# A mixture-of-experts and attention block on one core: weight chunks loaded ahead of the tile pairs, earlier gathers, reciprocal roots seeded by ScalarE, and one last sum on ScalarE and GpSimd

**Trace summary.** One profiled execution on the slowest core, in us unless ns is written; L12 is line 12 of the kernel. 1 busy time (PEld: TensorE's weight loads), 2 busy tenths in 40 slices (PEclk: granted clock), 3 DMA queues, 4 the chain that ended last, 5 costly groups with the idle time before them and its releaser, 6 DMA issues.

```text
span 1288.6 us, 20561 instructions
## 1 busy us (share of the span) xinstructions
PE 1126.2 (87%) x6368; PEld 974.7 (76%) x6368; DVE 872.6 (68%) x1930; ACT 719.2 (56%) x1463; POOL 355.0 (28%) x427
## 2 busy tenths in 40 slices
PE   4657995788898999999999999999999999858884
PEld 3547984577776787888888888888888787658874
DVE  6645536767676777878777778787777777643336
ACT  3335632465556676767676767676766565424441
POOL 2610038702001355320144330124001133323450
PEclk9978997989899999999999999999999999978897
DMA  4457443301001892580245470011000012732425
GB/s 156 167 168 215 148 115 106 83 2 33 1 1 55 264 325 74 169 311 1 87 155 181 151 239 1 9 33 50 1 1 1 2 66 105 267 119 80 123 72 196
DMA packets 63833, 139.48 MB, mean 108 GB/s; under 512 B 12010, under 2 KB 47468, under 8 KB 62576
## 3 DMA queue, kind: packets, MB, share of 16 engines
q1 hardware_dynamic: 56672, 119.26, 28.5%
q0 software_dynamic: 7056, 18.91, 4.3%
HBM read 102.45 MB, written 73.82 MB: 137 GB/s over the span
## 4 chain that ended last, share of the span: by engine, by line
PE 69%; issue 9%; DVE 9%; SPq 4%; ACT 3%; DMA 3%; POOL 3%; another core or an unknown queue 1%; POOLq 0%; DVEq 0%; ACTq 0%
PE bank L1390 14%; PE bank L1392 13%; PE bank L1391 13%; PE bank L1621 8%; PE bank L1629 4%; PE bank L1630 4%; PE bank L1631 4%; PE bank L1646 2%; PE bank L1647 2%; PE bank L1648 2%; POOL xs_dram L502 2%; SPq L391 1%; SPq L381 1%; DMA work<-xs_dram 1%; PE bank L1401 1%
## 5 line engine op out<-in xcount | busy, mean ns | idle before, releaser
L1390 PE MATMUL bank<-R 128*128 128x512 f32 (+2 forms) x1056 | 411.6, 390 | 56.7 <-ACT work L811 23.7
L1391 PE MATMUL bank<-R 128*128 128x512 f32 (+2 forms) x1056 | 388.6, 368 | 0.0
L1392 PE MATMUL bank<-R 128*128 128x512 f32 (+2 forms) x1056 | 388.6, 368 | 0.0
L1390 PEld LDWEIGHTS bank<-R 128*128 128x128 f32 x1056 | 211.3, 200 | 94.0 <-ACT work L811 27.9
L1392 PEld LDWEIGHTS bank<-R 128*128 128x128 f32 x1056 | 211.8, 201 | 29.6
L1391 PEld LDWEIGHTS bank<-R 128*128 128x128 f32 x1056 | 212.4, 201 | 22.9
L811 ACT ACTIVATE work<-bank,soft 128x512 f32<-128x512 f32 x256 | 175.3, 689 | 76.0 <-DVE soft L1214 71.8
L1214 DVE TENSOR_REDUCE soft<-bank 128x1 f32<-128x512 f32 x256 | 174.4, 690 | 63.7 <-PE bank L1392 62.0
L1207 DVE SCALAR_TENSOR_TENSOR R<-bank,bias,R 128x512 fp32r<-128x512 f32 x192 | 143.7, 748 | 79.9 <-ACT R L805 72.7
L822 ACT ACTIVATE R<-bank 128x512 fp32r<-128x512 f32 x256 | 139.4, 598 | 66.6 <-PE bank L1621 64.9
L1227 DVE TENSOR_TENSOR R<-bank,R 128x512 fp32r<-128x512 f32 x256 | 167.8, 679 | 4.8 <-ACT R L822 2.5
(11 more groups left out here) (135 smaller groups left out, 1598.2 us busy)
## 6 DMA issues: line engine op xcount, KB each, us to landing
xs_dram<-in_empty SPq DMA_DIRECT2D x16, 2184.5 KB, 11.5
work<-in_ffn_w SPq DMA_DIRECT2D x34, 384.0 KB, 4.6
w_dram<-work SPq DMA_DIRECT2D x16, 768.0 KB, 4.0
R<-w_dram SPq DMA_DIRECT2D x16, 768.0 KB
work<-in_codes SPq DMA_DIRECT2D x64, 128.0 KB
work<-in_scales SPq DMA_DIRECT2D x256, 32.0 KB
work<-xs_dram SPq DMA_DIRECT2D x48, 128.5 KB
work<-xs_dram SPq DMA_DIRECT2D x48, 128.0 KB
```

The source lines that it names most:

```text
L1390: nc.tensor.matmul(out, ah, bh, start=(i == 0 and first), stop=False)
L1391: nc.tensor.matmul(out, ah, bl, start=False, stop=False)
L1392: last = nc.tensor.matmul(out, al, bh, start=False, stop=(i == n - 1))
```

**Old kernel.**

| what | value |
|---|---|
| median of 3 runs | 1286.08 us (1281.34 to 1288.15) |
| the profiled execution, its own time | 1290.35 us |
| span of its trace | 1288.6 us |
| TensorE matmul busy | 1126.2 us (87%) |
| VectorE busy | 872.6 us (68%) |
| ScalarE busy | 719.2 us (56%) |
| GpSimd busy | 355.0 us (28%) |
| mean granted TensorE clock | 0.946 of full speed |

**Computes.**

```python
x = x + 0.5 * ffn(layernorm(x))
x = x + attn(layernorm(x))      # q, k, v, o weights are FP4-grid codes times block scales
x = x + 0.5 * ffn(layernorm(x))

def ffn(h):                     # flat: 2048 tokens, 16 experts, top 2
    probs = softmax(flat @ router_w.T)
    w, idx = top_k(probs, 2); w = w / w.sum(-1)
    shared = (silu(flat @ shared_gate_w) * (flat @ shared_up_w)) @ shared_down_w
    routed[token] += w * ((silu(xs @ gate_w[e]) * (xs @ up_w[e])) @ down_w[e])
    return shared + routed
```

**Modification.**

- All 18 chunks are loaded and split before the first tile pair: SyncE issues them ahead of the tile loads, and ScalarE and VectorE split them between the steps of the routing and of the first shared products. No split is left within the pairs.
- SyncE issues the first four attention weight parts within the tile loads (at pairs 14, 16, 18, 20) instead of behind the last stores. GpSimd starts the gather of batch 0 as soon as all results are stored, ahead of the high and low halves of these parts, and the gather of batch 1 after two further parts instead of five. The first half of batch 1's sum moves ahead of attention on VectorE, the others one unit forward.
- The reciprocal root of a layer norm was 12 small VectorE operations from an integer seed with three Newton steps; now VectorE adds epsilon (`variance`), ScalarE computes Ln and Exp, and VectorE makes one Newton step. The first batch before attention keeps the old form (now called `root`). In attention, the statistics of a batch are moved one unit forward or split between two units. The table of ScalarE's functions that is loaded ahead is the one that holds both Ln and Exp.
- In routing, `choose` of a batch comes ahead of the statistics of a later one. The fill of the rows behind the experts' own is issued between the two halves of the last batch's scatter.
- At the end of the program, batch 1's last sum leaves VectorE: ScalarE multiplies the gathered rows by their weights (eight activations into `yw`) and GpSimd adds them to `X` (two additions of 128x1024). Batch 1's two output stores are issued last.
- `y_last` uses the semaphores of `x_in`, and `words` shares one with `toff`.

```diff
-PRE_CHUNKS = 9
-WITH_PAIR = (2, 2, 1, 1, 1, 1, 1)
-CHUNK_AT = {2: 9, 3: 10, 4: 11, 6: 12, 8: 13, 10: 14, 12: 15, 14: 16, 15: 17}
...
 RES_F = 16 * (NR // (2 * RESULTS))
 STORE_AT = 11
+PART_AT = {14: 0, 16: 1, 18: 2, 20: 3}
...
 BEHIND = {56: ("L1", 0), 58: ("R1", 0), 60: ("L1", 1), 61: ("R1", 1)}
-COMBINE = {0: ((1, 0), (1, 1)), 3: ((2, 0),), 4: ((2, 1),), 7: ((3, 0),), 8: ((3, 1),)}
-STATS = {1: ("a", 1), 5: ("a", 2), 9: ("a", 3), 53: ("1", 0), 57: ("1", 1)}
+COMBINE = {0: (1, 1), 2: (2, 0), 3: (2, 1), 6: (3, 0), 7: (3, 1)}
+STATS = {0: ("a", 1), 4: ("a", 2), 8: ("a", 3), 53: ("1", 0), 57: ("1", 1)}
 STATS_END = {60: ("1", 2)}
 CHOOSE = {58: 0, 61: 1}
+RSTD = {u + 1: x for u, x in list(STATS.items()) + list(STATS_END.items())}
...
         sp.wait_ge(s["r_ev"], p + 1)
         sp.dma_start(m.y_tiles[2 * p * P:(2 * p + 2) * P, :].rearrange("(j p) d -> p j d", p=P),
                      m.dnb[:, p % RESULTS].rearrange("p (j d) -> p j d", j=2)).then_inc(m.put[p % RESULTS], 16)
+    def part(n):
+        b = n % 4
+        wait(sp, s["wprep"], n - 3)
+        if n == 0:
+            sp.wait_ge(s["w_lo"], NCHUNK)
+        sp.dma_start(m.raw[:, 0, b, :], t["codes"][n]).then_inc(m.raw_in[b], 16)
+        for k in range(4):
+            sp.dma_start(m.raw[32 * k:32 * k + 32, 1, b, :], t["scales"][n:n + 1, k, :].broadcast_to([32, PART]))\
+                .then_inc(m.raw_in[b], 16)
     def tile_loads(f):
         sp.wait_ge(s[f"toff{f}"], 1)
...
                 m.toff[0:1, i0:i0 + group], engines=[SP_ENGINE], min_val=0, max_val=XROWS - P)
             i0 += group
             for i, v in enumerate(at, i0 - group):
-                if f == 0 and i in CHUNK_AT:
-                    chunk(CHUNK_AT[i])
                 if i >= NT:
                     sp.wait_ge(s["r_xt"], NPAIR * f + i // 2 - NT // 2 + 1)
                     if f == 1:
...
                 sp.dma_start(m.rows[:, i % NT, 0:width], m.xs_dram[f][bass.ds(v, P), :]).then_inc(m.xs_in[i // 2 % (NT // 2)], 16)
                 if f == 0 and i % 2 and i // 2 >= STORE_AT:
                     store(i // 2 - STORE_AT)
+                    if i // 2 in PART_AT:
+                        part(PART_AT[i // 2])
         if f == 0:
             for p in range(NPAIR - STORE_AT, NPAIR):
                 store(p)
...
         sp.wait_ge(s["pre_mul"], 2 * (e + 1))
         sp.dma_start(m.w_dram[e], m.pre_w.rearrange("p l n -> p (l n)")).then_inc(s["pre_out"], 16)
-    for c in range(STAGES, PRE_CHUNKS):
+    for c in range(STAGES, NCHUNK):
         chunk(c)
     tile_loads(0)
-    for n in range(PARTS_G):
+    for n in range(4, PARTS_G):
         part(n)
     for n in range(PARTS_G, PARTS_G + HG):
...
         sp.wait_ge(sem, RES_F)
     for b in range(B):
         y_loads(b)
-    for b in range(B):
+    for b in (0, 2, 3, 1):
         out_v = t["out"][b * S:(b + 1) * S, :].rearrange("(p t) d -> p t d", p=P)
         for h in range(2):
-            sp.wait_ge(s["comb1"], 2 * b + h + 1)
+            if b == 1:
+                sp.wait_ge(s["comb1p"], 1)
+            else:
+                sp.wait_ge(s["comb1"], 2 * max(b - 1, 0) + h + 1)
             n = QB * b + 2 * h
             sp.dma_start(out_v[:, 2 * h:2 * h + 2, :], m.X[:, n:n + 2, :]).then_inc(s["out"], 16)
     sp.wait_ge(s["out"], 2 * 16 * B)
...
             nc.gpsimd.indirect_dma_start(
                 out=m.xs_words, out_offset=bass.IndirectOffsetOnAxis(ap=m.fill[:, 0:1], axis=0),
                 in_=m.X.rearrange("p t d -> p (t d)"), in_offset=None).then_inc(s["fill0"], 16)
-        for k in range(TOPK):
-            to_experts(0, q, k, rows_of(q), s["scat0"], D)
+        to_experts(0, q, 1, rows_of(q), s["scat0"], D)
     st = Steps(pool, s["pool_steps"])
     pool.wait_ge(s["b_in"], 16)
...
     for kind, hh in values:
         scaled(0, kind, hh)
-    pool.wait_ge(s["r_dn"], NPAIR)
-    for kind, hh in values[:3]:
-        halved(0, kind, hh)
     for sem in m.put:
         pool.wait_ge(sem, 16 * (NPAIR // RESULTS))
     pool.wait_ge(s["gpos"], TOPK)
     gather(0)
-    halved(0, *values[3])
-    weights(0, others[:5])
+    pool.wait_ge(s["r_dn"], NPAIR)
+    for kind, hh in values:
+        halved(0, kind, hh)
+    weights(0, others[:2])
     gather(1)
-    weights(0, others[5:])
+    weights(0, others[2:])
     gather(2)
     weights(1, values)
     gather(3)
...
     results()
+    pool.wait_ge(s["x_add"], 2 * QB + 4)
+    xb = m.X[:, QB:2 * QB, :]
+    for k in range(TOPK):
+        pool.wait_ge(s["weighted"], k + 1)
+        ins = nc.gpsimd.tensor_tensor(xb, xb, m.yw[:, k], ALU.add)
+        if k == 0:
+            st.link(ins)
+        else:
+            ins.then_inc(s["comb1p"], 1)
 def act_program(nc, act, m, s):
     X, bank = m.X, m.bank
+    lnact = [0]
+    def rstd(ph, q):
+        ln = m.ln[:, q % 2]
+        act.wait_ge(s[f"ve{ph}"], q + 1 - (ph == "a"))
+        nc.scalar.activation(ln[:, 1, :], ln[:, 0, :], ACT.Ln).then_inc(s["lnact"], 1)
+        lnact[0] += 1
+        act.wait_ge(s["lnact"], lnact[0])
+        nc.scalar.activation(ln[:, 1, :], ln[:, 1, :], ACT.Exp, scale=-0.5).then_inc(s["lnact"], 1)
+        lnact[0] += 1
     def normalize(ph, q, dst, tiles):
         act.wait_ge(s[f"rstd{ph}"], q + 1)
         for i in tiles:
...
                 wait(act, s["r_ht"], NPAIR * f + p - 1)
                 gate = bank[2 + b][:].rearrange("p (j n) -> p j n", j=2)[:, :, 0:FE]
                 nc.scalar.activation(m.hr[:, b], gate, ACT.Silu).then_inc(s["r_silu"], 1)
-                if f == 0 and p < len(WITH_PAIR):
-                    split_hi(WITH_PAIR[p])
             if 0 <= p - 1 < NPAIR:
                 b = (p - 1) % 2
                 act.wait_ge(s["r_ht"], NPAIR * f + p)
...
             xt_hi(ph, q, kt, bk + kt)
-    nc.scalar.preload_act_table_set("exp_and_others")
+    nc.scalar.preload_act_table_set("natural_log_exp_and_others")
+    rstd(0, 0)
     normalize(0, 0, rows_of(0), (0, 1))
     act.wait_ge(s["rw_in"], 16)
     nc.scalar.activation(m.rw[:, :, 0, :], m.rwT[:], ACT.Copy).then_inc(s["rw"], 1)
     xt_his(0, 0, 0)
+    rstd(0, 1)
     normalize(0, 1, rows_of(1), range(QB))
     xt_his(0, 1, 0)
+    rstd(0, 2)
+    split_hi(1)
     normalize(0, 2, rows_of(2), range(QB))
-    split_hi(1)
     xt_his(0, 2, 0)
+    rstd(0, 3)
+    split_hi(2)
     normalize(0, 3, rows_of(3), range(QB))
     split_hi(2)
     xt_his(0, 3, 0)
-    split_hi(3)
+    split_hi(4)
     choice_weights(0)
-    for k in range(2 * EARLY[0]):
+    split_hi(2)
+    shared(0, 0)
+    shared_hi(0, 0)
+    split_hi(2)
+    shared(0, 1)
+    shared_hi(0, 1)
+    for k in range(2, 2 * EARLY[0]):
         shared(0, k)
         shared_hi(0, k)
-    split_hi(PRE_CHUNKS - 6)
+    split_hi(NCHUNK)
     tiles(0)
     xna = lambda b: m.xna[:, b % 2]
...
         shared(1, k)
         shared_hi(1, k)
+    act.wait_ge(m.y_last[1], 16 + 32)
+    for k in range(TOPK):
+        for i in range(QB):
+            ins = nc.scalar.activation(m.yw[:, k, i, :], m.yx[:, 1, k, i, :], ACT.Copy, scale=m.wt[:, k, QB + i:QB + i + 1])
+        ins.then_inc(s["weighted"], 1)
...
             st.did(v_.bn_aggr(m.mv[:, QB * q + i, :], m.stats[:, i, :]))
         st.settle()
+    def variance(ph, q):
+        v_.tensor_scalar(m.ln[:, q % 2, 0, :], m.mv[:, QB * q:QB * q + QB, 1], LN_EPS, None, ALU.add)\
+            .then_inc(s[f"ve{ph}"], 1)
+    lnact = [0]
     def rstd(ph, q):
+        ve, r0, a, b = (m.ln[:, q % 2, i, :] for i in range(4))
+        tiles = slice(QB * q, QB * q + QB)
+        lnact[0] += 2
+        dve.wait_ge(s["lnact"], lnact[0])
+        dve.wait_ge(s[f"ve{ph}"], q + 1 - (ph == "a"))
+        st.link(v_.scalar_tensor_tensor(out=a, in0=ve, scalar=-0.5, in1=r0, op0=ALU.mult, op1=ALU.mult))
+        st.link(v_.tensor_tensor(b, a, r0, ALU.mult))
+        st.link(v_.scalar_tensor_tensor(out=m.rstd[:, 0, tiles], in0=b, scalar=1.5, in1=r0, op0=ALU.add, op1=ALU.mult))
+        v_.scalar_tensor_tensor(out=m.rstd[:, 1, tiles], in0=m.mv[:, tiles, 0], scalar=-1.0,
+                                in1=m.rstd[:, 0, tiles], op0=ALU.mult, op1=ALU.mult).then_inc(s[f"rstd{ph}"], 1)
+    def root(ph, q):
         ve, r0, a, b = (m.ln[:, q % 2, i, :] for i in range(4))
         tiles = slice(QB * q, QB * q + QB)
...
                 dve.wait_ge(s["r_silu"], NPAIR * f + p + 1)
                 up = bank[2 + b][:].rearrange("p (j n) -> p j n", j=2)[:, :, FE:2 * FE]
                 v_.tensor_tensor(m.hr[:, b], up, m.hr[:, b], ALU.mult).then_inc(s["r_h"], 1)
-                if f == 0 and p < len(WITH_PAIR):
-                    split_lo(WITH_PAIR[p])
             if f == 0 and p - 8 in range(TOPK):
                 in_tiles(p - 8)
             if 0 <= p - 1:
...
     st.link(v_.tensor_copy(m.A[0:1, 0, :], m.cst[0:1, C_EB:C_EB + NE]))
     st.did(v_.tensor_copy(m.tri[:], m.tri_one[:, 0:P]))
     v_.tensor_copy(m.one[:], m.tri_one[:, P:2 * P]).then_inc(s["tri"], 1)
+    choose(0, 0, L0)
     dve.wait_ge(m.x_in[2], 16)
     statistics("0", 2)
```

(58 more changed lines are left out.)

**Effect.** Change in run time: -2.5%.

| what | before | after |
|---|---|---|
| median | 1284.38 us (8 runs, 1280.97 to 1288.15) | 1252.70 us (8 runs, 1247.99 to 1256.84) |
| ratio | | 0.9752, 95% interval 0.9731 to 0.9774 |
| span of the trace | 1288.6 us | 1248.3 us |
| mean granted TensorE clock | 0.946 | 0.965 |

What follows compares the result with a forecast made beforehand. Attention unchanged, the path to the end was taken to run through the tile pairs, the stores and gathers behind them, and the last sums. 1286 - 14 - 5 - 1 + 1 = 1267 us, expected between 1257 and 1280 us.

Steps and rivals of the forecast that it cites:

- The attention units keep their work: Attention, two thirds of the time: its units keep their work, and the change acts on the stages around them.
- the roots with the order of routing give 1 us: Layer-norm roots and routing: the shorter roots and the order of routing together gain 1 us.
- The pairs give 14 us: Tile pairs: with the chunks gone from among them, 14 us gained, after a later start and some slow early pairs.
- 87 us against 64 us for 23 pairs: Tile pairs: without chunks 23 pairs need 64 us instead of the 87 us from 83.07 to 169.73 us.
- six pairs up to 120 us: Early tile pairs: only about six done by 120 us, taking 37 us where six at 2.80 us take 17.
- the 5 that were taken off: Start of the tile pairs: some 5 us later, from nine chunks moved into routing, three staging buffers and the DMA share.
- The gather gives 5 us: Stage behind the last store: with weight parts ready the gather starts sooner, and 5 us are gained.
- the 12 us that were expected: First gather, behind the last store: starts some 12 us sooner with the weight parts ready.
- the shared products filled the rest: Gather stage: shared products on PE fill much of the 12 us by which the gather starts sooner, leaving 5 us.
- The last sum gives nothing: End of the kernel: VectorE's sum of batch 1 (3.38 us) lay in the wait for PE's last product; nothing gained.
- The 1 us for two stores behind the last: End of the kernel: two more output stores behind the last cost 1 us.

**Why the prediction named the right parts and missed the largest.**

The change made the kernel 31.7 us faster (1284.38 to 1252.70 us), and the main cause is the new reciprocal root of the layer norms in attention. With the old root put back behind the statistics the kernel took 1272.2 us, 19.5 us more; with the new root, and the places of statistics and routing that go with it, but none of the other parts, it took 1264.9 us, 21.1 us less than before. With nine chunks put back among the tile pairs it took 1260.7 us (8.0 us more), with the old order of weight parts and gathers 1256.1 us (3.4 us more, within the uncertainty), with the last sum back on VectorE 1252.8 us (0.1 us more). By the medians the four undone parts come to 31.0 of the 31.7 us. By the ratios to the kernel before, each taken in one comparison, they are 19.6, 5.8, 0.3 and -1.7 us, 24 in all, and each is uncertain by about 5 us. So the root's share is clear, and whether the rest adds up without a remainder is not shown.

- **"The attention units keep their work", and the roots with the order of routing give 1 us: wrong, and this is the step that failed.** Attention took 868.3 us before and 849.0 after in the traces. The prediction priced the shorter roots at next to nothing and left attention out, although the diff changes them in seven stages of attention and behind it. Per stage the old root is a chain of 13 dependent operations of four elements each, 0.20 us apart, 2.5 us in all (963.58 to 966.12 us), in front of the row maxima. In units 53 and 57 nothing hid it: ScalarE's exponentials wait for the maxima and TensorE's next products for those, and TensorE stood idle for 2.25 and 2.22 us. In the first units the root held TensorE up on a second path. ScalarE has the normalizing of the next batch in front of its exponentials, and that waited for the root, here in unit 1 of the kernel before:

```profile
259.15 2.07 ACT L692 ACTIVATE work<-X,rstd 128x256 f32<-128x256 f32 x4 [5.71 <-DVE rstd L938]
261.13 0.67 ACT L811 ACTIVATE work<-bank,soft 128x512 f32<-128x512 f32 x1
```

TensorE waited 5.6 us for these exponentials, and 4.1 us in unit 5. The trace of before had the places in its unit lengths: units 1, 5, 9, 53 and 57 have 20.7, 20.0, 18.7, 16.9 and 17.2 us, where units 2, 6, 10, 52 and 58 have 14.6, 14.6, 15.3, 12.7 and 13.7. The changed kernel does that normalizing one unit behind the statistics; this move was not tried by itself, and it stayed when the old root was put back. Then attention took 860.6 us, 11.7 more than in the changed kernel, in the trace of an execution that was faster than the median of that run.
- **Fewer steps count; what the place adds is less sure.** The same 12-step root moved one unit later took 1264.3 us, 11.6 us above the changed kernel and 7.9 below the old root behind the statistics; the intervals of the last two overlap. The Trainium skill, page "VectorE: DVE Perf Modes", section on the TRN2 errata, says that VectorE and ScalarE operations which read SBUF pay a fixed time per instruction, so that many small ones pay it many times. The trace agrees for VectorE: 0.16 us for four elements from SBUF, and 0.69 us for a sum of 512 (128x512, `R<-work,R`).
- **A stall could be paid again through the clock.** In units 53 and 57 of the kernel before the mean granted clock is 0.90, in those after 1.00. With the old root put back behind the statistics, the first product behind the stall of unit 53 waited as long as before, and yet the clock stayed at full speed. Before, then with the old root put back:

```profile
967.60 0.50 PE L1390 MATMUL bank<-R 128*128 128x512 f32 x1 [2.25 <-ACT work L811]
...
949.08 0.50 PE L1442 MATMUL bank<-R 128*128 128x512 f32 x1 [2.25 <-ACT work L838]
```

Busy us by window, of TensorE, its weight loads, VectorE, ScalarE and GpSimd, then granted clock, DMA share and GB/s. The first fence is unit 53 before and 2 us within it, the second the unit in the changed kernel, the third with the old root put back:

```profile
963.80:980.70 16.90, 14.64 (x71) 12.06 (x70) 11.60 (x31) 8.85 (x18) 5.04 (x4) 0.90 0.00 1
969.00:971.00 2.00, 2.00 (x6) 1.54 (x6) 1.42 (x4) 1.54 (x4) 2.00 (x2) 0.50 0.00 0
```

```profile
936.60:949.60 13.00, 13.00 (x72) 10.92 (x72) 10.14 (x23) 9.08 (x20) 3.72 (x4) 1.00 0.01 2
```

```profile
945.30:960.60 15.30, 13.05 (x71) 10.89 (x70) 11.60 (x31) 8.66 (x18) 4.85 (x4) 1.00 0.01 1
```

Unit 53 gave up 4.0 us for a root of 2.5. Of these, 2.4 are the stall (15.3 us with the old root back, 12.9 in the changed kernel). The other 1.6 went with about 3.4 us at the lower of the clock's two levels (1.2 instead of 2.4 GHz; a mean of 0.90 over 16.9 us is 3.4 us at half speed), behind the idle time; unit 57 is alike. But the same idle time had no fall of the clock behind it in either unit of the other execution, so the idle time alone does not decide it, and what else does is open.
- **The pairs give 14 us: the mechanism was right, the size too large; 8.0 measured.** Without the splits most pairs run at their steady 2.80 us, and the time from the first pair to the last result is 13.8 us shorter in the two traces (9.7 with the second trace that has the same code there). But the prediction set 87 us against 64 us for 23 pairs: the 87 ran to the last store at 169.73 us, which lies 8.3 us behind the start of the last pair, and the 64 hold only steps from start to start. From the second pair's start to the last one's there were 78.3 us against 61.6 at the steady rate, so 16.7 us could be gained, not 23. (It also counted six pairs up to 120 us, where the trace starts eight.) And the start of the pairs moved 7.3 us, not the 5 that were taken off. Some 4 of these are the chunks': the last low half was split from 81.6 us on, and VectorE's sum behind it held the first transposes. The others were there with nine chunks back among the pairs too (first pair at 79.9 us instead of 76.5). This term alone would have made the prediction too optimistic.
- **The gather gives 5 us: not contradicted.** It started 20.4 us sooner by the trace: 6.6 of that are the earlier end of the pairs, and from the last store to the gather 3.0 us passed instead of 16.8, near the 12 us that were expected. (The prediction took 186.49 us for the end of the first group of gathers; it is the start.) At the end of the kernel 3.4 us of it were left by the medians and 0.3 by the ratios, which is not resolved from nothing. The weight parts in SyncE's queue lengthened the pairs: with them behind the stores again, the pairs ended 3.5 us earlier by the traces. That the shared products filled the rest, as was expected, no run tested.
- **The last sum gives nothing: right.** It lay in VectorE's wait for the last product. The 1 us for two stores behind the last did not show.

So two large terms were off in opposite directions, 14 for 8 and 1 for 19.5, and the gain was 31.7 us where 19 were forecast. The miss would have been larger without the first error.

**What to carry to other kernels.**

Before a change to small operations is called small, look up where each stands in the pipelined loop: a chain of 2.5 us of dependent four-element operations, in front of the value that the next engine waits for, cost its length or nearly that in three of the six attention units that had it (units 4, 53 and 57), more in unit 8 where the matmul clock was also lower (0.82), 0.7 us in one and nothing in one. Compare the lengths of loop iterations that should be alike; those that are longer name the work to shorten, or to move to a place where its engine waits anyway. A load moved ahead of a stage pays only with what is left once the stage starts later: nine chunks taken out of the pairs made them 13.8 us shorter by the traces and moved their end 6.6 us forward. And where a stage is priced from a trace, count steps from start to start on both sides: a time that runs to the last store holds the last pair's way out too.

**What the runs showed of the hardware.**

- A ScalarE activation of 4 elements per partition took 0.20 to 0.21 us and a VectorE operation of that size 0.16 us, each dependent step 0.20 us on VectorE. Handing Ln and Exp to ScalarE cost no table load within attention: the traces before and after both have four loads, 1283 ns each. The Trainium skill, page "ScalarE: Activation LUTs", section on table sets, says that one set holds both functions; the trace agrees: no load stands between them.
- The same idle time of TensorE (2.25 and 2.22 us, behind the same products of units 53 and 57) was followed by about 3.4 us at half of the full clock in the kernel before, and by none in the trace with the old root put back.
- GpSimd added 128x1024 float32 tiles in 2.37 us each beside VectorE's 0.69 us accumulation, with no lengthening of the latter that the trace shows.
- Two executions with the same code for the pairs (the changed kernel, and the one with only the last sum put back) began the last result's copy at 162.5 and 166.9 us, and started attention's first unit at 221.2 and 226.2 us. A difference of 4 or 5 us in these stages between two single traces says nothing by itself.
